# Reordering the head of the first stage: row statistics before the masks on VectorE, query and turned blocks before the context means on TensorE

## What was changed

Only the order of steps and the numbers of rests change. On VectorE the statistics of batch 0 with `eps.0` and `rsq.0`, and those of batch 1 with `eps.1`, come ahead of `mask1` and `mask2`; `means.0` comes behind the masks and ahead of `stat.2.0` and `rsq.1`. On TensorE `query` and the four blocks of batch 0 come ahead of `mean.0`, and `mean.1` comes behind `flip.1.0`. ScalarE's order is the same. The rests up to `flip.1.0` are 14, 13, 3, 3, 14 and 12 products long where they were 14, 14, 9, 3 and 3, and two later ones have 4 in place of 2; a rest is renumbered where one more stands ahead of it.

```diff
-PE_1 = "rest.0 qbias rest.1 mean.0 rest.2 flip.0.0 mean.1 flip.0.1 query flip.0.2 flip.0.3 rest.3 flip.1.0 rest.4 flip.1.1 match.0 flip.1.2 flip.1.3 matcht.0 rest.5 match.1 rest.6 matcht.1 flip.2.0 rest.7 wturn.0 rest.8 mix.0.0
+PE_1 = "rest.0 qbias rest.1 query flip.0.0 flip.0.1 rest.2 flip.0.2 rest.3 flip.0.3 rest.4 mean.0 rest.5 flip.1.0 mean.1 flip.1.1 match.0 flip.1.2 flip.1.3 matcht.0 rest.6 match.1 rest.7 matcht.1 flip.2.0 rest.8 wturn.0 rest.9 mix.0.0
...
-DVE_1 = "bqb mask1 mask2 stat.0.0 stat.0.1 stat.0.2 stat.0.3 eps.0 means.0 rsq.0 stat.1.0 stat.1.1 stat.1.2 stat.1.3 eps.1 stat.2.0 rsq.1 stat.2.1
+DVE_1 = "bqb stat.0.0 stat.0.1 stat.0.2 stat.0.3 eps.0 rsq.0 stat.1.0 stat.1.1 stat.1.2 stat.1.3 eps.1 mask1 mask2 means.0 stat.2.0 rsq.1 stat.2.1
...
 RESTS = [
     (14, 0, None, None),
-    (14, 0, None, None),
-    (9, 0, None, None),
+    (13, 0, None, None),
     (3, 2, None, None),
-    (3, 3, None, None),
+    (3, 2, None, None),
+    (14, 2, None, None),
+    (12, 2, None, None),
     (2, 4, None, None),
-    (2, 4, None, None),
-    (2, 5, None, None),
+    (4, 4, None, None),
+    (4, 5, None, None),
     (2, 5, None, None),
```

More of the change, by code:

```diff
@@ L55, in constants @@
     return c, l1
-PE_1 = "rest.0 qbias rest.1 mean.0 rest.2 flip.0.0 mean.1 flip.0.1 query flip.0.2 flip.0.3 rest.3 flip.1.0 rest.4 flip.1.1 match.0 flip.1.2 flip.1.3 matcht.0 rest.5 match.1 rest.6 matcht.1 flip.2.0 rest.7 wturn.0 rest.8 mix.0.0 mix.0.1 mean.2 flip.2.1 rest.9 flip.2.2 flip.2.3 wturn.1 mix.0.2 mix.0.3 match.2 mix.1.0 mix.1.1 mean.3 matcht.2 mix.1.2 rest.10 flipb.0.0 rest.11 flipb.0.1 mix.1.3 rest.12 flipb.0.2 rest.13 wturn.2 flipb.0.3 rest.14 mix.2.0 route.0 rest.15 routet.0 mix.2.1 mix.2.2 flip.3.0 rest.16 flipb.1.0 mix.2.3 rest.17 flipb.1.1 rest.18 count.0 flipb.1.2 rest.19 flipb.1.3 rest.20 route.1 flip.3.1 flip.3.2 routet.1 rest.21 flip.3.3 rest.22 list.0 match.3 upp.0.0 matcht.3 count.1 gate.0.0 flipb.2.0 rest.23 flipb.2.1 rest.24 flipb.2.2 gate.0.1 upp.0.1 flipb.2.3 rest.25 route.2 down1.0.0 wturn.3 routet.2 rest.26 mix.3.0 mix.3.1 list.1 mix.3.2 mix.3.3 upp.1.0 rest.27 gate.1.0 down1.0.1 flipb.3.0 flipb.3.1 rest.28 count.2 flipb.3.2 rest.29 flipb.3.3 rest.30 route.3 upp.1.1 routet.3 upp.2.0 gate.1.1 list.2 down1.0.2 gate.2.0 rest.31 down1.1.0 count.3 down1.1.1 upp.2.1 gate.2.1 down1.0.3 down1.1.2 list.3 rest.32 down1.1.3 rest.33 down1.2.0 down1.2.1 down1.2.2 turn.0 down1.2.3"
@@ new lines @@
+PE_1 = "rest.0 qbias rest.1 query flip.0.0 flip.0.1 rest.2 flip.0.2 rest.3 flip.0.3 rest.4 mean.0 rest.5 flip.1.0 mean.1 flip.1.1 match.0 flip.1.2 flip.1.3 matcht.0 rest.6 match.1 rest.7 matcht.1 flip.2.0 rest.8 wturn.0 rest.9 mix.0.0 mix.0.1 mean.2 flip.2.1 rest.10 flip.2.2 flip.2.3 wturn.1 mix.0.2 mix.0.3 match.2 mix.1.0 mix.1.1 mean.3 matcht.2 mix.1.2 rest.11 flipb.0.0 rest.12 flipb.0.1 mix.1.3 rest.13 flipb.0.2 rest.14 wturn.2 flipb.0.3 rest.15 mix.2.0 route.0 rest.16 routet.0 mix.2.1 mix.2.2 flip.3.0 rest.17 flipb.1.0 mix.2.3 rest.18 flipb.1.1 rest.19 count.0 flipb.1.2 rest.20 flipb.1.3 rest.21 route.1 flip.3.1 flip.3.2 routet.1 rest.22 flip.3.3 rest.23 list.0 match.3 upp.0.0 matcht.3 count.1 gate.0.0 flipb.2.0 rest.24 flipb.2.1 rest.25 flipb.2.2 gate.0.1 upp.0.1 flipb.2.3 rest.26 route.2 down1.0.0 wturn.3 routet.2 rest.27 mix.3.0 mix.3.1 list.1 mix.3.2 mix.3.3 upp.1.0 rest.28 gate.1.0 down1.0.1 flipb.3.0 flipb.3.1 rest.29 count.2 flipb.3.2 rest.30 flipb.3.3 rest.31 route.3 upp.1.1 routet.3 upp.2.0 gate.1.1 list.2 down1.0.2 gate.2.0 rest.32 down1.1.0 count.3 down1.1.1 upp.2.1 gate.2.1 down1.0.3 down1.1.2 list.3 rest.33 down1.1.3 rest.34 down1.2.0 down1.2.1 down1.2.2 turn.0 down1.2.3"
@@ L60 @@
 ACT_1 = "tanh rlog.0 norm.0.0 norm.0.1 turn1.0.0 norm.0.2 norm.0.3 turn1.0.1 rlog.1 msb turn1.0.2 norm.1.0 turn1.0.3 norm.1.1 turn1.1.0 turn1.1.1 rlog.2 norm.1.2 norm.1.3 matchc.0 turn1.1.2 turn1.1.3 norm.2.0 norm.2.1 pexp.0 matchc.1 wt.0 pexp.1 norm.2.2 norm.2.3 turn1.2.0 turn1.2.1 turn1.2.2 rlog.3 wt.1 turn1.2.3 matchc.2 rlogb.0 normb.0.0 normb.0.1 pexp.2 turn1b.0.0 turn1b.0.1 normb.0.2 normb.0.3 turn1b.0.2 wt.2 turn1b.0.3 rlogb.1 routec.0 soft1.0 norm.3.0 soft2.0 norm.3.1 normb.1.0 soft3.0 turn1b.1.0 normb.1.1 normb.1.2 turn1b.1.1 turn1b.1.2 normb.1.3 norm.3.2 turn1b.1.3 turn1.3.0 routec.1 turn1.3.1 soft1.1 norm.3.3 soft2.1 turn1.3.2 turn1.3.3 soft3.1 rlogb.2 matchc.3 normb.2.0 silu1.0.0 normb.2.1 normb.2.2 turn1b.2.0 turn1b.2.1 pexp.3 turn1b.2.2 silu1.0.1 normb.2.3 turn1b.2.3 routec.2 wt.3 soft1.2 soft2.2 rlogb.3 soft3.2 normb.3.0 normb.3.1 silu1.1.0 turn1b.3.0 normb.3.2 turn1b.3.1 normb.3.3 turn1b.3.2 turn1b.3.3 routec.3 soft1.3 soft2.3 soft3.3 silu1.1.1 silu1.2.0 silu1.2.1 turn.0"
-DVE_1 = "bqb mask1 mask2 stat.0.0 stat.0.1 stat.0.2 stat.0.3 eps.0 means.0 rsq.0 stat.1.0 stat.1.1 stat.1.2 stat.1.3 eps.1 stat.2.0 rsq.1 stat.2.1 stat.2.2 stat.2.3 eps.2 stat.3.0 stat.3.1 means.1 stat.3.2 stat.3.3 rsq.2 score.0 top.0 pdif.0 pair.0 score.1 top.1 xadd.0.0 pdif.1 pair.1 eps.3 statb.0.0 xadd.0.1 statb.0.1 xadd.0.2 xadd.0.3 means.2 statb.0.2 statb.0.3 epsb.0 xadd.1.0 xadd.1.1 rsqb.0 statb.1.0 xadd.1.2 score.2 top.2 pdif.2 means.3 pair.2 xadd.1.3 statb.1.1 statb.1.2 statb.1.3 epsb.1 xadd.2.0 rsq.3 rsqb.1 statb.2.0 plus1.0 relu.0 xadd.2.1 plus3.0 statb.2.1 root0.0 xadd.2.2 rank.0 statb.2.2 place.0 hot.0 plus1.1 relu.1 xadd.2.3 plus3.1 statb.2.3 root0.1 epsb.2 rank.1 lacc.0 rsqb.2 score.3 place.1 mul.0.0 top.3 pdif.3 hot.1 mul.0.1 pair.3 wts.0 accx.0.0 xadd.3.0 plus1.2 statb.3.0 xadd.3.1 statb.3.1 xadd.3.2 statb.3.2 relu.2 xadd.3.3 statb.3.3 epsb.3 lacc.1 plus3.2 rsqb.3 root0.2 rank.2 mul.1.0 place.2 hot.2 accx.0.1 plus1.3 wts.1 relu.3 plus3.3 wts.2 root0.3 lacc.2 rank.3 mul.1.1 accx.0.2 mul.2.0 accx.1.0 place.3 hot.3 wts.3 accx.0.3 accx.1.1 lacc.3 ids0 mul.2.1 accx.1.2 accx.2.0 accx.1.3 accx.2.1 accx.2.2 turn.0 accx.2.3"
@@ new lines @@
+DVE_1 = "bqb stat.0.0 stat.0.1 stat.0.2 stat.0.3 eps.0 rsq.0 stat.1.0 stat.1.1 stat.1.2 stat.1.3 eps.1 mask1 mask2 means.0 stat.2.0 rsq.1 stat.2.1 stat.2.2 stat.2.3 eps.2 stat.3.0 stat.3.1 means.1 stat.3.2 stat.3.3 rsq.2 score.0 top.0 pdif.0 pair.0 score.1 top.1 xadd.0.0 pdif.1 pair.1 eps.3 statb.0.0 xadd.0.1 statb.0.1 xadd.0.2 xadd.0.3 means.2 statb.0.2 statb.0.3 epsb.0 xadd.1.0 xadd.1.1 rsqb.0 statb.1.0 xadd.1.2 score.2 top.2 pdif.2 means.3 pair.2 xadd.1.3 statb.1.1 statb.1.2 statb.1.3 epsb.1 xadd.2.0 rsq.3 rsqb.1 statb.2.0 plus1.0 relu.0 xadd.2.1 plus3.0 statb.2.1 root0.0 xadd.2.2 rank.0 statb.2.2 place.0 hot.0 plus1.1 relu.1 xadd.2.3 plus3.1 statb.2.3 root0.1 epsb.2 rank.1 lacc.0 rsqb.2 score.3 place.1 mul.0.0 top.3 pdif.3 hot.1 mul.0.1 pair.3 wts.0 accx.0.0 xadd.3.0 plus1.2 statb.3.0 xadd.3.1 statb.3.1 xadd.3.2 statb.3.2 relu.2 xadd.3.3 statb.3.3 epsb.3 lacc.1 plus3.2 rsqb.3 root0.2 rank.2 mul.1.0 place.2 hot.2 accx.0.1 plus1.3 wts.1 relu.3 plus3.3 wts.2 root0.3 lacc.2 rank.3 mul.1.1 accx.0.2 mul.2.0 accx.1.0 place.3 hot.3 wts.3 accx.0.3 accx.1.1 lacc.3 ids0 mul.2.1 accx.1.2 accx.2.0 accx.1.3 accx.2.1 accx.2.2 turn.0 accx.2.3"
@@ L62 @@
 POOL_1 = "fetch.0 fetch.1"
 SP_1 = "acc2.1 acc2.0 hn.0.0 hn.0.1 acc2.2 acc2.3 hn.0.2 hn.1.0 hn.1.1 hn.2.0 hn.2.1 acc.3.0 acc.0.0 hn.3.0 hw.0 hn.0.3 hn.3.1 hn.2.2 hn.1.2 acc.0.1 hn.3.2 hn.1.3 hw.1 acc.3.1 hn.3.3 acc.3.2 acc.3.3 acc.0.2 hn.2.3 hw.3 hw.2 acc.1.0 acc.1.1 acc.0.3 acc.2.0 acc.2.1 acc.1.2 acc.1.3 acc.2.2 acc.2.3"
-PE_3 = "rest.34 gates.0 upps.0 rest.35 gates.1 kflip.0 upps.1 rest.36 flip3.0.0 downs.0 flip3.0.1 downs.1 flip3.0.2 downs.2 flip3.0.3 downs.3 route1.0 up3.0.0 gate3.0.0 up3.0.1 routet1.0 aflip.0 gate3.0.1 gate3.0.2 up3.0.2 ascore.0 up3.0.3 gate3.0.3 count1.0 up3.0.4 gate3.0.4 pflip.0 gate3.0.5 av.0 down3.0.0 flip3.1.0 down3.0.1 kflip.1 flip3.1.1 down3.0.2 aflip.1 flip3.1.2 flip3.1.3 ascore.1 down3.0.3 gate3.1.0 up3.1.0 pflip.1 gate3.1.1 up3.1.1 up3.1.2 gate3.1.2 av.1 gate3.1.3 route1.1 up3.1.3 gate3.1.4 kflip.2 gate3.1.5 aflip.2 up3.1.4 ascore.2 routet1.1 down3.1.0 rest.37 pflip.2 down3.1.1 av.2 count1.1 down3.1.2 flip3.2.0 flip3.2.1 kflip.3 down3.1.3 aflip.3 flip3.2.2 flip3.2.3 ascore.3 route1.2 gate3.2.0 routet1.2 up3.2.0 gate3.2.1 pflip.3 up3.2.1 count1.2 gate3.2.2 av.3 up3.2.2 up3.2.3 gate3.2.3 gate3.2.4 flip3.3.0 flip3.3.1 up3.2.4 flip3.3.2 flip3.3.3 gate3.2.5 route1.3 down3.2.0 down3.2.1 down3.2.2 routet1.3 gate3.3.0 down3.2.3 up3.3.0 gate3.3.1 up3.3.1 up3.3.2 gate3.3.2 gate3.3.3 count1.3 up3.3.3 rest.38 gate3.3.4 gate3.3.5 up3.3.4 rest.39 down3.3.0 down3.3.1 down3.3.2 down3.3.3 rest.40 turnl1"
@@ new lines @@
```

(1 more changed line is left out.)

## The computation

```python
x = x + jnp.tanh(g_xattn[0]) * _L0_xattn_ref(_layernorm(x), ctx, desc_router, W_q, b_q, itok)   # stage 1
x = x + jnp.tanh(g_ffn[0])   * _L0_ffn_ref(_layernorm(x), ...)     # 32 experts, 6 of them for each token
x = x + jnp.tanh(g_xattn[1]) * _L1_xattn_ref(_layernorm(x), ctx, ctx)
x = x + jnp.tanh(g_ffn[1])   * _L1_ffn_ref(_layernorm(x), ...)     # 8 experts, 2 for each token
return x

def _L0_xattn_ref(token_states, set_states, desc_router, W_q, b_q, token_to_sets):
    q = jnp.einsum('bsd,ed->bse', token_states, W_q) + b_q
    scores = jnp.einsum('bse,ne->bsn', q, desc_router) * scale
    mask = ((token_to_sets[:, :, None] == jnp.arange(num_sets)) & valid[:, :, None]).any(axis=1)
    scores = jnp.where(mask[None, :, :], scores, neg_inf)
    topk_vals, topk_idx = jax.lax.top_k(scores, 2)
    ...
    weights = jax.nn.softmax(scores, axis=-1)
    return jnp.einsum('bsn,bnd->bsd', weights, set_states)
```

## The kernel as it stood

| | |
|---|---|
| time, median of 3 (lowest to highest) | 1150.91 us (1148.37 to 1151.64) |
| profiled execution: time, span | 1146.67 us, 1144.9 us |
| busy over the span: TensorE, VectorE, ScalarE | 92%, 57%, 39% |
| 17 to 24 us: busy TensorE, VectorE; granted clock | 0.00 us, 6.21 us; 0.83 |
| 24 to 31 us: busy TensorE; granted clock | 6.79 us; 0.50 |
| 50 to 60 us: busy TensorE, VectorE | 9.32 us, 8.71 us |
| 60 to 80 us: busy TensorE, VectorE | 18.88 us, 17.21 us |
| 80 to 120 us: busy TensorE, VectorE | 37.82 us, 34.58 us |
| 120 to 160 us: busy TensorE, VectorE | 38.86 us, 34.01 us |
| one `norm`, one `turn1` on ScalarE | 0.81 us, 0.60 us |
| `stat` of a block on VectorE, start to start | 1.01 us |
| one `flip`, one `mean` at full clock on TensorE | 0.65 us, 1.4 us |

### Its profile

One profiled execution on the slowest core, in us unless ns is written; L12 is line 12 of the kernel. 1 busy time (PEld: TensorE's weight loads), 2 busy tenths in 40 slices (PEclk: granted clock), 3 DMA queues, 4 the chain that ended last, 5 costly groups with the idle time before them and its releaser, 6 DMA issues.

```text
span 1144.9 us, 15165 instructions
## 1 busy us (share of the span) xinstructions
PE 1053.4 (92%) x5109; PEld 776.6 (68%) x5109; DVE 654.9 (57%) x1357; ACT 442.0 (39%) x609; POOL 318.5 (28%) x243
## 2 busy tenths in 40 slices
PE   4999999799999999997999999999499999999995
PEld 4656455688788889874767657475377777777773
DVE  3788888444345554435866566133366666666662
ACT  1545441133334443321343332110265555555552
POOL 0000000245455555640020022002134343443442
PEclk8999999999999999998999999899799999999998
DMA  9520012899999999848023042078323332333330
GB/s 315 200 102 19 19 67 85 296 280 257 321 270 273 262 272 263 225 69 298 17 32 116 10 47 24 32 313 286 137 50 58 63 67 56 69 60 65 66 60 9
DMA packets 57100, 158.40 MB, mean 138 GB/s; under 512 B 11795, under 2 KB 12307, under 8 KB 51616
## 3 DMA queue, kind: packets, MB, share of 16 engines
q1 hardware_dynamic: 32000, 90.11, 23.7%
q0 software_dynamic: 21056, 44.66, 20.2%
q10 hardware_dynamic: 3968, 22.66, 5.5%
HBM read 116.20 MB, written 45.80 MB: 142 GB/s over the span
## 4 chain that ended last, share of the span: by engine, by line
PE 58%; DVE 19%; DMA 9%; issue 4%; ACT 4%; DVEq 2%; POOL 1%; ACTq 1%; SPq 0%; POOLq 0%
PE pb L547 11%; PE pb L395 8%; DVE parts L1010 8%; PE pb L397 7%; PE pb L396 7%; PE pb L649 5%; PE pb L690 4%; DMA big<-hn_rows,big 4%; PE pb L498 3%; DVE inner L1022 2%; PE pb L466 2%; DVE big L1018 2%; PE pb L402 2%; DVEq L1448 2%; DVE big L1010 2%
## 5 line engine op out<-in xcount | busy, mean ns | idle before, releaser
L547 PE MATMUL pb<-big 128*128 128x192 f32 x1024 | 174.0, 329 | 7.4 <-DVE big L1022 6.1
L547 PEld LDWEIGHTS pb<-big 128*128 128x128 f32 x1024 | 168.9, 191 | 14.2 <-issue 11.8
L1010 DVE TENSOR_TENSOR parts<-w,parts 128x1408 fp32r<-128x1408 f32 x78 | 127.5, 1635 | 32.7 <-DVE big L1010 20.1
L1527 POOL DMA_INDIRECT out<-big x39 | 91.9, 2357 | 175.3 <-ACT big L990 169.9
L395 PE MATMUL pb<-bigr 128*128 128x512 f32 (+2 forms) x320 | 131.3, 410 | 1.3 <-DVE big L1014 0.9
L1500 POOL DMA_INDIRECT acc_rows<-big x64 | 93.9, 1467 | 123.3 <-ACT big L842 109.5
L395 PE MATMUL pb<-parts,turned 128*128 128x352 f32 x312 | 107.7, 345 | 21.2 <-DVE parts L1010 20.0
L1484 POOL DMA_INDIRECT big<-hn_rows,big x64 | 61.7, 964 | 234.2 <-DVE big L1018 207.7
L397 PE MATMUL pb<-bigr 128*128 128x512 f32 (+2 forms) x320 | 126.8, 396 | 0.0
L396 PE MATMUL pb<-bigr 128*128 128x512 f32 (+2 forms) x320 | 126.7, 396 | 0.0
L977 ACT ACTIVATE parts<-w 128x1408 fp32r x78 | 107.9, 1383 | 16.6 <-PE pb L397 10.0
(11 more groups left out here) (147 smaller groups left out, 1552.7 us busy)
## 6 DMA issues: line engine op xcount, KB each, us to landing
big<-in_we SPq DMA_DIRECT2D x32, 1024.0 KB, 8.3
rawr<-in_we SPq DMA_DIRECT2D x32, 512.0 KB, 5.1
w<-in_we ACTq DMA_DIRECT2D x1, 8704.0 KB, 33.5
hn_rows<-big SPq DMA_DIRECT2D x32, 256.0 KB, 2.4
big<-acc_rows SPq DMA_DIRECT2D x32, 256.0 KB, 4.2
acc_rows<-big SPq DMA_DIRECT2D x28, 256.0 KB, 2.6
w<-in_we ACTq DMA_DIRECT2D x1, 6528.0 KB, 28.4
big<-in_x SPq DMA_DIRECT2D x4, 1024.0 KB, 15.5
```

The lines of the kernel that those rows point to most:

```text
L547: r = e.matmul(ps[:, m * CAP:(m + 1) * CAP], WR[b % 4][:, at_:at_ + 128], XT[b % 2][:, k, :], start=(k == 0), stop=(k == 3))
L1010: e.tensor_tensor(out_, x, y, op).then_inc(s_dve, c.up())
L1527: e.indirect_dma_start(OUT, bass.IndirectOffsetOnAxis(ap=IDI[:, b:b + 1], axis=0), YS1[b % 3], None, compute_op=ALU.add, bounds_check=2047 ...
```

## Forecast, written ahead of the run

The written order, not arithmetic, was taken to bound the head: a 4.3 us lead at rsq.1, first scores from 46.13 to about 41.5, at most 0.3 us for longer rests, hence 4.5 us less, 1146.4 us, range 1143.0 to 1150.3.

## Measured

Change in run time: -0.46%.

| | before | changed |
|---|---|---|
| time, median (lowest to highest) | 1149.31 us (1148.25 to 1151.64) | 1144.19 us (1143.42 to 1146.3) |
| ratio to before, 95% interval | | 0.9954 (0.994 to 0.9968) |
| profiled execution: time, span | 1146.67 us, 1144.9 us | 1143.42 us, 1141.6 us |

The median before is now that of six executions, the three of the table ahead among them, so the gain is told by the ratio. The change saves 0.46%, about 5.3 us. Timed once more on another chip it saved 0.25% (0.9975, 0.9959 to 0.9992), about 2.9 us; both intervals hold a saving of 3.7 to 4.7 us.

The account below looks back on a forecast made before the run.

Parts of the forecast that it names:

- the written order bound the head, not the loads: Head: x lands by about 7 us, yet batch 0's statistics begin only at 21.09, behind masks waiting for itok.
- TensorE would set the pace: Head: statistics finish near 16.4, TensorE's query near 20.4 and blocks near 24.7, so mean.0 starts near 28.0.
- The mean was charged with 1.4 us: Head, behind mean.0's start: mean 1.4, means.0 0.75 and stat.2.0 0.9 us put rsq.1 near 31.1.
- 4.3 us off the first scores: Head: rsq.1 near 31.1 against 35.36, a lead of 4.3 us; first scores from 46.13 to about 41.5.
- two later rests, longer by two products each, cost at most 0.3 us: Behind match.1 and matcht.1: two longer rests cost at most 0.3 us, and nothing else is added.
- a late load of batch 1's x might spoil it: Head, strongest way to no gain: late x holds masks, mean.0 and rsq.1; lead shrinks to 1 us, 1150 us total.
- the clock would stay at 2.4 GHz in the head: Head: the clock should stay at 2.4 GHz, since TensorE no longer stands idle for 7 us.
- a lead won in the head lasts to the end of the stage: From 50 to 160 us: TensorE about 95% and VectorE 86% busy, so the lead should last to the kernel's end.
- the long rests were the price of the clock: Head, around mean.0: the 14 rests ahead of it take 3.3 us, so it starts near 28.0.

## Afterwards

### Why the prediction was right, and where a step of it missed

The forecast was 1146.4 us, 4.5 us less; measured were 1144.19 us, 5.3 us less by the ratio (and 2.9 us less on a second chip). The main cause of the gain is that batch 0's statistics, its four turned blocks and the query product now run while the context is still on its way. The first scores came 5.2 us earlier, measured from the landing of the bias. Both engines' new orders are needed for that lead: VectorE's alone brought the scores 1.1 us later and the time 0.24% up (1.0009 to 1.0039), TensorE's with the masks still ahead of the statistics brought them 2.8 us later, at a ratio of 1.0009. Of the 5.2 us, 2.3 came with a full clock alone (36.0 us down to 33.7); VectorE's order added 0.1 to that (33.6), and the rest came with TensorE's order (30.8, on the second chip 31.4). For the time it is not shown that TensorE's order is needed, as the last paragraph of this part says.

- That the written order bound the head, not the loads: right. Batch 0's statistics started at 10.19 us in place of 21.09, and nothing of the data held them.
- That TensorE would set the pace: right. Forecast were mean.0 at 28.0, `rsq.1` at 31.1 and the first scores at 41.5 us; measured 27.2, 30.2 and 40.5. Half a microsecond of that is a copy that came 0.5 us sooner in this execution. The mean was charged with 1.4 us, said to be at full clock; at full clock it took 1.12, and the 1.41 of before was taken at a clock of 0.82 (30 to 35 us). And 4.3 us off the first scores gives 41.8, not 41.5; the scores did gain about half a microsecond more than `rsq.1`, since a wait of 0.59 us for TensorE ahead of them was gone.
- That two later rests, longer by two products each, cost at most 0.3 us: right. From the first scores to the first expert list it was 63.04 us before and 63.07 changed.
- That a late load of batch 1's x might spoil it: it didn't. Its statistics followed batch 0's at 15.93 us without a wait.
- That the clock would stay at 2.4 GHz in the head: right, 1.00 from 17 to 31 us where it had been 0.83 and 0.50. The 5.2 us hold about 2.3 us which a full clock alone also brings there. The Trainium skill, in "TensorE: Matmul & The Clock Gate", Part 1, says that recent activity of the engine releases the clock and that it falls back when the engine is idle; the traces agree, with 0.50 behind a wait of 7.26 us before, and with blocks of 1.09 us in place of 0.63 behind a wait of 3.85 us when the two long rests around mean.0 were left out. The fall of the next item is not of that kind: TensorE's records have no gap there.
- That a lead won in the head lasts to the end of the stage, because TensorE is 95% busy there: this step missed in the traces. The lead lasted to the second expert list (5.6 us at 138 us) and was 2.4 us at 149 us. The granted clock fell to half behind the list's 24 short products, and the same products took 9.0 us in place of 5.7. Six of the eight traces show this, both of the changed kernel among them, and also that of the old order with nothing changed but a rest of 43 products in place of 14, whose 2.3 us of the head were spent again there: ratio 0.9991 (0.9974 to 1.0007). A busy TensorE keeps a lead only at an equal clock. How far this holds for the timed executions is open: the one trace of the kernel before, which kept a full clock there, is of an unusually fast execution (1146.67 us, mean clock 0.976, where 29 others have a median of 0.973). If an ordinary one has the same fall, the change loses nothing there, which would fit the 5.3 us that were timed; no trace shows it.
- That the long rests were the price of the clock: the sum charged them and this was right (3.29 us), but they are worth nothing on balance. Without the two of them mean.0 came 2.3 us earlier, the clock fell, and the time was the same (0.9954, 0.9939 to 0.997).

Open is how much of the head's lead reaches the end. One trace of the changed kernel starts its last product 3.2 us ahead of the trace before, the other, from the second chip, 0.4 us behind it; the timed executions are 5.3 us shorter on one chip and 2.9 us on the other. That the forecast of 4.5 us lies between these is in part luck, since it counted on no loss behind the head, where the clock makes differences of 3 us. VectorE's order with TensorE's old order and a full clock (by 29 more products of rest), 2.2 us later than the change in the head, had the same ratio, 0.9975, as the change on that chip (0.9955 to 0.9995). So the time alone does not tell whether TensorE's new order adds anything to early statistics and a full clock.

### What to carry to other kernels

When a load comes late, look at what each engine's list holds behind the step that waits for it, and move ahead what has its data; but follow the chain over all engines, since here moving the statistics alone left ScalarE waiting 14.4 us for a turned block and lost time. A lead at the head is to be followed through landmarks of the trace to the end, with the granted clock beside it: under the old order, 29 more products without a result that kept the clock up were worth 2.3 us where they stood and nothing measurable at the end. And one trace of each kernel is not enough for it: look whether the traced execution's time and mean clock are those of the timed ones.

### What the hardware showed that was not expected

- The granted clock fell to half at about 140 us in a stretch in which TensorE's records have no gap (4.00 of 4.00 and 8.00 of 8.00 us busy). What ran before was a group of 24 products of 64 columns, about 90 ns each, with as many weight loads. The same group at 143.8 us, in the kernel before, was followed by a full clock, and at 146.0 us, with the masks ahead of the statistics, by half clock again; behind the list of batch 0, also 24 such products, the clock was 1.00 in all eight traces. The Trainium skill, in "TensorE: Matmul & The Clock Gate", Part 1, says that the point at which the clock changes varies with where the work falls. That would fit, but no run here moved the list by itself, so what decides is open.
- Two traces of the same kernel on two chips agree within 0.6 us up to 210 us and differ by 3.3 us at 830 us, in work with the same instructions.
